# A recommendation kernel: one work order laid out from modelled arrivals, embedding copies split over two engines, grams of two batch tiles in pairs

**Profile.** How to read it: one execution, slowest core, us unless ns; L and a number is a source line. 1 busy time by engine, 2 the same in 40 slices (tenths; PEclk the granted TensorE clock), 3 DMA queues, 4 the chain that set the end, 5 groups by cost and what they waited for, 6 DMA issues and landing times.

```text
span 308.5 us, 3166 instructions
## 1 busy us (share of the span) xinstructions
PE 255.2 (83%) x1054; PEld 209.0 (68%) x1054; DVE 137.9 (45%) x216; ACT 163.3 (53%) x248; POOL 150.7 (49%) x214
## 2 busy tenths in 40 slices
PE   7097889189949599889399998479899968999995
PEld 7076668167828488778288887258688856888884
DVE  3635523425343765445644644573233323566203
ACT  4673517794777675545769579753222221464100
POOL 5888888888888888888888840000000000000000
PEclk9679999789998879957989999755555557999999
DMA  7956456546363533314534454354023302555000
GB/s 256 347 192 196 134 193 218 163 135 194 115 178 93 138 90 88 88 23 99 203 96 147 142 184 122 116 179 134 1 45 103 120 1 46 148 176 142 1 2 0
DMA packets 14694, 38.92 MB, mean 126 GB/s; under 512 B 3417, under 2 KB 4769, under 8 KB 14573
## 3 DMA queue, kind: packets, MB, share of 16 engines
q1 hardware_dynamic: 11140, 35.22, 36.8%
q0 software_dynamic: 3328, 3.41, 5.0%
q10 hardware_dynamic: 209, 0.08, 0.1%
HBM read 37.31 MB, written 1.39 MB: 125 GB/s over the span
## 4 chain that ended last, share of the span: by engine, by line
PE 43%; ACT 26%; DVE 14%; issue 14%; DMA 3%; SPq 1%; ACTq 0%; DVEq 0%
PE slot L641 32%; ACT ET L474 13%; PE slot L618 11%; ACT w_hi L455 8%; DVE w_lo L519 6%; DMA w_raw<-w 3%; DVE T L533 2%; DVE G L556 2%; ACT x_hi L467 2%; DVE x_lo L538 1%; DVE slot L584 1%; ACT X L464 1%; ACT G L485 1%; SPq L398 1%; DVE ET L544 1%
## 5 line engine op out<-in xcount | busy, mean ns | idle before, releaser
L641 PE MATMUL slot<-w_hi,x_hi 128*128 128x500 f32 (+5 forms) x256 | 111.1, 434 | 40.9 <-DVE x_lo L538 30.2
L435 POOL DMA_INDIRECT E<-emb,row_idx x104 | 115.6, 1111 | 30.0 <-POOL pace L440 26.3
L519 DVE TENSOR_TENSOR w_lo<-w_raw,w_hi 128x1000 fp32r<-128x1000 f32 (+5 forms) x64 | 76.1, 1201 | 86.0 <-ACT w_hi L455 75.7
L641 PE MATMUL slot<-w_lo,x_hi 128*128 128x500 f32 (+5 forms) x256 | 107.4, 419 | 0.0
L641 PE MATMUL slot<-w_hi,x_lo 128*128 128x500 f32 (+5 forms) x256 | 106.9, 418 | 0.0
L641 PEld LDWEIGHTS slot<-w_hi,x_hi 128*128 128x128 f32 (+2 forms) x256 | 52.9, 207 | 58.1 <-issue 46.1
L455 ACT CAST w_hi<-w_raw 128x1000 fp32r<-128x1000 f32 (+5 forms) x64 | 65.1, 1029 | 30.9 <-PE slot L641 25.4
L641 PEld LDWEIGHTS slot<-w_hi,x_lo 128*128 128x128 f32 (+2 forms) x256 | 53.0, 207 | 11.6
L641 PEld LDWEIGHTS slot<-w_lo,x_hi 128*128 128x128 f32 (+2 forms) x256 | 53.7, 210 | 9.9
L618 PEld LDWEIGHTS slot<-ET 64*128 64x128 f32 x256 | 46.0, 275 | 15.1 <-issue 10.7
L618 PE MATMUL slot<-ET 64*128 64x104 f32 x256 | 49.4, 368 | 7.9 <-DVE parked L549 3.6
(11 more groups left out here) (25 smaller groups left out, 32.6 us busy)
## 6 DMA issues: line engine op xcount, KB each, us to landing
w_raw<-w SPq DMA_DIRECT2D x26, 501.0 KB
w_raw<-w SPq DMA_DIRECT2D x26, 500.0 KB
w_raw<-w SPq DMA_DIRECT2D x4, 457.9 KB
w_raw<-w SPq DMA_DIRECT2D x4, 457.0 KB
E<-emb,row_idx POOLq DMA_INDIRECT x104
gram_dram<-G SPq DMA_DIRECT2D x4, 338.0 KB
w_all<-w SPq DMA_DIRECT2D x1, 1001.0 KB
w_raw<-w SPq DMA_DIRECT2D x2, 411.0 KB
```

The source lines that it names most:

```text
L435: nc.gpsimd.indirect_dma_start(out=E[:, k % ER, j, :], out_offset=None, in_=emb_rows, in_offset=bass.IndirectOffsetOnAxis(ap=row_idx[:, at ...
L519: nc.vector.tensor_tensor(lo, w_source(m), hi.bitcast(F32), ALU.subtract).then_inc(w_split, 1)
L641: last = nc.tensor.matmul(slot[s][:, q * BANK:q * BANK + CHUNKS[h][q][1]], x, w[:, cols], start=(first and m == 0), stop=(end and m == 2))
```

**Timings so far.**

| what | value |
|---|---|
| time, median of 3 runs | 311.56 us (311.17 to 323.23) |
| time of the profiled execution | 310.27 us |
| its span | 308.5 us |
| TensorE (PE) busy | 255.2 us, 83% |
| ScalarE (ACT) busy | 163.3 us, 53% |
| VectorE (DVE) busy | 137.9 us, 45% |
| GpSimd (POOL) busy | 150.7 us, 49% |
| granted TensorE clock, mean | 0.834 of full |

**Reference program.**

```python
N_DENSE, N_FIELDS, VOCAB, K = 13, 26, 6250, 64
field_idx = jnp.arange(N_FIELDS)
sparse_embed = emb_tables[field_idx[None, :], x_sparse]        # 512 x 26 x 64
z = sparse_embed.reshape(B, N_FIELDS * K)
gram = jnp.einsum('bik,bjk->bij', sparse_embed, sparse_embed)
iu, ju = jnp.triu_indices(N_FIELDS, k=1)
inner = gram[:, iu, ju]                                        # 325 pairs
dnn_in = jnp.concatenate([x_dense, z, inner], axis=-1)         # 2002 wide
h = jax.nn.relu(dnn_in @ w1 + b1)
out = jax.nn.sigmoid(h @ w2 + b2)
```

**Modification.** The order of work is now made by a fuller model of the engines' clocks, with a duration for each kind of work, and copies, drains and gram evictions are steps with places of their own. A step that two engines share stands once in the list. `ET` copies are split: of four fields in a group, ScalarE does half 0 of three and both halves of the fourth, VectorE half 1 of three. Grams come in rounds of four (batch tiles 0 and 1, alternating between two banks) or of four for each of tiles 2 and 3 together, alternating between partitions 0 to 63 and 64 to 127. In the second half, cell (2, 1) is parked in SBUF after its embedding tiles, so its banks serve the grams, and all four cells of batch tiles 2 and 3 can be open at once; half 0 of arrived groups is done between those of half 1. All pair-product tiles of batch tiles 2 and 3 come last.

```diff
-LEAD = 4
 WARM = 15
 GROUPS = P // 4
 PER_BANK = 4
-PER_ROUND = 2 * PER_BANK
-ROUNDS = GROUPS // PER_ROUND
+ROUNDS = GROUPS // PER_BANK
 
 
 ORDER_Z = [t for g in GROUP_ORDER for t in GROUP_TILES[g]]
...
 SLOT = {(0, 0, "all"): 0, (0, 1, "z"): 3, (1, 0, "all"): 1, (1, 1, "all"): 2, (0, 1, "inner"): 3,
-        (2, 1, "all"): 0, (3, 1, "all"): 1, (2, 0, "all"): 2, (3, 0, "all"): 0}
-AUX = 3
-ET_PARTS = [(LAST, LAST + 1), (0, 3), (3, 5), (5, 6)]
+        (2, 1, "z"): 0, (3, 1, "all"): 1, (2, 0, "all"): 2, (3, 0, "all"): 3, (2, 1, "inner"): 0}
+AUX = {0: 3, 1: 3, 2: 0, 3: 0}
+
+
+ET_PARTS = [(LAST, LAST + 1), (0, 2), (2, 4), (4, 5), (5, 6)]
+
+
+GRAM_ROUNDS = [((bt,), rnd) for bt in (0, 1) for rnd in range(ROUNDS)] + [((2, 3), rnd) for rnd in range(ROUNDS)]
 
 
 def cell_of(bt, t, h):
-    if (bt, h) == (0, 1):
-        return (0, 1, "inner" if t >= ZT else "z")
+    if (bt, h) in ((0, 1), (2, 1)):
+        return (bt, h, "inner" if t >= ZT else "z")
     return (bt, h, "all")
 
 
@@ -95,7 +98,18 @@
     return ("product", PIECE[ph, t, h], bt)
 
 
...
-    def gram(bt):
-        return [("gram", bt, rnd) for rnd in range(ROUNDS)]
+    def gram(*bts):
+        return [("gram", n) for n, r in enumerate(GRAM_ROUNDS) if r[0] == bts]
 
     todo = []
     for g in GROUP_ORDER[:-1]:
         todo += a_group(g, 0) + a_group(g, 1)
-        if g == 1:
-            todo += [("constants",)]
     p, q = a_group(GROUP_ORDER[-1], 0), a_group(GROUP_ORDER[-1], 1)
     g0, g1 = gram(0), gram(1)
-    todo += [p[0], p[1], ("park",), p[2], g0[0], p[3], g0[1], q[0], g0[2], q[1], g0[3], ("bounce", 0)]
-    todo += [q[2], g1[0], q[3], g1[1], g1[2], ("inner", 0), g1[3], ("bounce", 1)]
-    todo += inner("A", 0, 0) + inner("A", 1, 0) + [("inner", 1)] + inner("A", 0, 1) + inner("A", 1, 1)
-
-    b1 = [product("B1", t, 1, bt) for t in ORDER_Z for bt in (2, 3)]
-    g2, g3 = gram(2), gram(3)
-    todo += b1[:-4]
-    todo += [b1[-4], b1[-3], g2[0], b1[-2], g2[1], b1[-1], g2[2]]
-    todo += [g2[3], ("bounce", 2)]
-    b2 = [product("B2", t, 0, bt) for t in ORDER_Z for bt in (2, 3)]
-    early = [product("B2", t, 0, 2) for t in ORDER_Z[:3]]
-    todo += [early[0], g3[0], early[1], g3[1], early[2], g3[2], ("inner", 2)]
-    i2 = inner("B1", 1, 2)
-    todo += [i2[0], g3[3], ("bounce", 3), i2[1], i2[2]]
-    rest = [s for s in b2 if s not in early]
-    todo += rest[:6] + [("inner", 3)] + inner("B1", 1, 3) + rest[6:]
+    todo += [p[0], p[1], ("park", 0), p[2]] + g0[:2] + [p[3]] + g0[2:4] + q[:1] + g0[4:6] + q[1:2] + g0[6:]
+    todo += [("bounce", 0)] + q[2:3] + g1[:2] + q[3:] + g1[2:] + [("bounce", 1)]
+    todo += inner("A", 0, 0) + inner("A", 1, 0) + inner("A", 0, 1) + inner("A", 1, 1)
+
+    def b_group(ph, h, g):
+        return [product(ph, t, h, bt) for bt in (2, 3) for t in GROUP_TILES[g]]
+
+    for g in GROUP_ORDER[:4]:
+        todo += b_group("B1", 1, g)
+    todo += b_group("B2", 0, LAST) + b_group("B1", 1, 3) + b_group("B2", 0, 0) + b_group("B1", 1, 4)
+    todo += b_group("B2", 0, 1)
+    last = b_group("B1", 1, 5)
+    todo += last[:2] + [("park", 2)] + last[2:]
+    rest = [s for g in (2, 3, 4, 5) for s in b_group("B2", 0, g)]
+    todo += mixed(rest[:9], gram(2, 3)) + [("bounce", 2), ("bounce", 3)] + rest[9:]
+    todo += inner("B1", 1, 2) + inner("B1", 1, 3)
     todo += inner("B2", 0, 2) + inner("B2", 0, 3)
     return todo
 
 
+def et_halves(i, by):
+
+    if by == "act":
+        return (0, 1) if i == 3 else (0,)
+    return () if i == 3 else (1,)
+
+
...
-    return 5.5 + 1.25 * sum(GROUP_GATHERS[g] for _, g in ARRIVALS[:k + 1])
+    return 6.0 + 1.65 * sum(GROUP_GATHERS[g] for _, g in ARRIVALS[:k + 1])
...
+    def can_split():
+        return split < len(order) and (split < HL or order[split - HL] in freed)
+
+    def do_split():
+        nonlocal split, act, dve
+        start = max(act, freed.get(order[split - HL], 0.0) if split >= HL else 0.0)
+        emit("split", split)
+        act = start + 1.06
+        dve = max(dve, act) + 1.23
+        w_at[split] = dve
+        split += 1
+        load()
+
...
+    def background(until):
+
         while True:
+            if inners and inners[0][1] <= act + 0.2 and act < until:
+                do_inner()
+            elif evacs and evacs[0][1] <= max(act, dve) + 0.2 and min(act, dve) < until:
+                do_evac()
+            elif crossed < turned and act < until:
+                do_cross()
+            elif drains and drains[0][1] <= dve and dve < until:
+                do_drain()
+            elif turned < len(ARRIVALS) and landing(turned) <= dve + 0.6 and dve < until:
+                do_turn()
+            elif can_split() and split <= begun + 3 and freed.get(order[split - HL], 0.0) <= act and act < until:
+                do_split()
+            elif copy_ready() and act < until + late() and dve < until + 1.5 + 0.5 * late():
+                do_copy()
+            elif can_split() and freed.get(order[split - HL], 0.0) <= act and max(act, dve) < until:
+                do_split()
             else:
...
+                while turned <= k:
+                    do_turn()
+                while crossed <= k:
+                    do_cross()
+                key = (bt, GROUP_OF[t])
+            else:
+                while (bt, None) not in x_at:
+                    do_inner()
+                key = (bt, None)
+            while split <= m:
+                do_split()
+            pe = max(pe, x_at[key] + 0.1, w_at[m] + 0.1) + 1.37
...
-                    halves = (0,) if "dve" in et_engines(part) else (0, 1)
-                    for to, src in et_copies(bt, part, i, halves):
+                        act.wait_ge(gram_done, last_round(bt - 2))
+                    for h in et_halves(i, "act"):
+                        to, src = et_copy(bt, part, i, h)
                         last = nc.scalar.copy(to, src)
                     last.then_inc(et_by_act, 1)
                 if step[0] == "park":
-                    act.wait_ge(half_done, 1)
-                    nc.scalar.copy(parked[:, 0:500], slot[AUX][:, 0:500]).then_inc(parked_act, 1)
-                if step[0] == "gram":
-                    bt, rnd = step[1:]
-                    act.wait_ge(gram_done, gram_count(bt, rnd))
-                    if bt >= 2:
-                        act.wait_ge(g_stored, 16 * (bt - 1))
-                    for s in (0, 1):
-                        last = nc.scalar.copy(gram_place(bt % 2, s, rnd), gram_view(s))
+                    act.wait_ge(half_done, ENDED.index((step[1], 1, "z")) + 1)
+                    if step[1] == 2:
+                        act.wait_ge(drained, 2 * (DRAINS.index((0, 1, "inner")) + 1))
+                    nc.scalar.copy(parked[:, 0:500], slot[SLOT[step[1], 1, "z"]][:, 0:500]).then_inc(parked_act, 1)
+                if step[0] == "evac":
+                    act.wait_ge(gram_done, step[1] + 1)
+                    rnd = GRAM_ROUNDS[step[1]][1]
+                    for bt, b in gram_banks(step[1]):
+                        if bt >= 2:
+                            act.wait_ge(g_stored, 16 * (bt - 1))
+                        for s in (0, 1):
+                            last = nc.scalar.copy(gram_place(bt % 2, s, rnd), gram_view(bt, s, b))
                     last.then_inc(g_copied_act, 1)
...
+                    n = step[1]
+                    bts, rnd = GRAM_ROUNDS[n]
                     if n == 0:
                         pe.wait_ge(parked_act, 1)
                         pe.wait_ge(parked_dve, 1)
                         pe.wait_ge(et_pad_ready, 1)
-                    elif (bt, rnd) == (2, 0):
-                        pe.wait_ge(drained, 2 * (DRAINS.index((0, 1, "inner")) + 1))
-                    if n > 0:
-                        pe.wait_ge(g_copied_act, n)
-                        pe.wait_ge(g_copied_dve, n)
+                    elif (bts, rnd) == ((2, 3), 0):
+                        pe.wait_ge(parked_act, 2)
+                        pe.wait_ge(parked_dve, 2)
+                    back = 2 if len(bts) == 1 else 1
+                    if n >= back:
+                        pe.wait_ge(g_copied_act, n - back + 1)
+                        pe.wait_ge(g_copied_dve, n - back + 1)
                     if rnd == 0:
-                        pe.wait_ge(et_by_act, et_count(bt, "act"))
-                        pe.wait_ge(et_by_dve, et_count(bt, "dve"))
-                    for q in range(PER_ROUND):
-                        e = ET[64 * r:64 * r + 64, PER_ROUND * rnd + q]
-                        at = BANK * (q // PER_BANK) + (q % PER_BANK) * 4 * FIELDS
-                        last = nc.tensor.matmul(slot[AUX][:, at:at + 4 * FIELDS], e.rearrange("k s f -> k (s f)"),
-                                                e[:, :, 0:FIELDS], start=True, stop=True)
+                        pe.wait_ge(et_by_act, max(et_count(bt, "act") for bt in bts))
+                        pe.wait_ge(et_by_dve, max(et_count(bt, "dve") for bt in bts))
```

(178 more changed lines are left out.)

49 lines of the change are left out of this document (31 added, 18 removed).

**Effect.** The kernel now needs 16.5% less time.

The kernel after takes 259.23 us, the median of 4 runs (258.22 to 259.71), beside 311.37 us (308.48 to 323.23) for the kernel before; the ratio is 0.8347, with a 95% interval of 0.8283 to 0.8412. The profiled executions have spans of 257.7 and 308.5 us.

What follows compares the result with a forecast made beforehand. TensorE was taken to set the end, losing time to arrivals and its clock; gains of 7, 13, about 6 and about 6 us made about 32 us off 311 us, giving 279 us, 8 in 10 between 259 and 297 us.

Steps and rivals of the forecast that it cites:

- Half of the 26 us of clock comes back, 13 us.: From 203 to 256 us grams and products run at clock 0.50; keeping TensorE fed returns half of 26 us, 13 us.
- The last groups wait for the copies into ET; sharing them and filling gaps with half 0 wins 7 us from 178 to 203 us.: From 178 to 203 us, three eighths of ScalarE's 55 us of copies go to VectorE and B2 products fill gaps: 7 us.
- About 12 us between 95 and 153 us, by two alternating banks and earlier copies.: Alternating banks and earlier copies return about 6 us from 133 to 153 us, about 6 more in the gram stretch ahead.
- 20 us of copies on VectorE fall mostly in idle time.: Added work: some 20 us of copies into ET on VectorE, mostly in its idle time.
- The forecast's 1.84 us for a round of one tile at full clock: A gram round of eight costs 3.67 us at half clock, so about 1.84 us at full clock if it scales.
- The rival, stalls of the modelled order and a tail at half clock for 325 us,: In-order queues stall; the tail after 178 us (42 products, 8 rounds) runs at half clock, about 325 us; slower given 0.08.

**Why the forecast was right in direction and 20 us too cautious.**

The forecast was 279 us with a range from 259 to 297 us; the kernel took 259.2 us, 0.2 us inside the low end, so the range held by a hair (one of the four runs, 258.2 us, lies outside). Faster by over 2% was given 0.84 and came out.

**The main cause.** TensorE no longer spends the second half's grams at half clock. Before, from 203 to 256 us, it was busy 48.93 us at a granted clock of 0.50, which holds 24.5 us over full clock; after, the same stretch has 46.55 us at 0.97, 1.4 us over. Over the whole span the same product gives 41 us before and 11 us after, so 30 of the 50.8 us won are clock; most of the rest is less idle time. What brought the clock back is shown in part: with everything else as after and only the second half's order, cells and gram rounds put back, the kernel took 284.7 us (275.8 to 289.4), 25 us more by the median and 18 us at the low end, and the half clock came back (0.74 from 180 to 220 us, after 1.00 from 180 to 200 us and 0.94 from 200 to 230 us). In its run of 275.8 us that is some 12 us of clock, half of what the kernel before lost there; the other half was not brought back by any one part alone. Further losses lie in the first half's grams. With the evictions and drains alone put back behind their matmuls the kernel took 275.1 us (273.8 to 278.0), 16 us more; with the copies into ET alone put back on ScalarE 275.7 us (268.1 to 281.6), 16 us more by the median and 10 us at the low end. These two overlap in part: both delay the end of batch tiles 0 and 1, from 142.2 to 158.2 and 153.1 us (163.1 us before), and with both put back at once, and the copies one per step, the kernel took 277.7 us (277.3 to 291.6). With the order, the copies and the evictions put back together it took 325.7 us (314.9 to 331.5), more than the kernel before; but 24.3 us there are a wait of TensorE for the copies into ET that the kernel before does not have, so this does not show that the three make up the gain of 52 us.

Time won by product 64 is not all won at the end. With the evictions and drains put back, 16 us of delay at product 64 were 7.7 us at product 116, and grew to 16 us again where TensorE stood for weight loads that the list had put behind the grams' trips through DRAM; with the copies one per step, 6.6 us of delay at product 64 were gone at the end (258.3 us). It fits this that after the change the chain that ended last runs through the gathers up to 182 us.

How this low stretch begins shows in TensorE's record before, in slices of 2 us (busy us, count, granted clock, DMA share, GB/s):

```profile
192.00:194.00 2.00, 2.00 (x10) 1.00 0.82 244
194.00:196.00 2.00, 0.14 (x1) 1.00 0.29 38
196.00:198.00 2.00, 1.79 (x6) 0.85 0.55 208
198.00:200.00 2.00, 0.00 (x0) 0.50 0.00 0
200.00:202.00 2.00, 0.00 (x0) 0.50 0.53 162
```

From 194 to 202 us the engine was out of work for some 6 of 8 us, the clock fell to the lower of its two levels (1.2 of 2.4 GHz), and from 203 us on it stayed there for over 50 us although the engine was busy almost all the time, until the grams were over at 256 us. The Trainium skill, page "TensorE: Matmul & The Clock Gate", Part 1, says that the default state is throttled and that activity releases the throttle. The fall behind the gap agrees with that; the 50 us at 0.50 with TensorE 92% busy do not follow from it as said, and no run here shows what the chip missed in that mix.

A gap is not the only beginning. In the kernel after, TensorE was idle for 0.46 us in all from 104 to 129 us, and yet the clock was at 0.50 from 119 to 129 us:

```profile
116.00:118.00 2.00, 1.54 (x14) 1.00 0.49 108
118.00:120.00 2.00, 2.00 (x13) 0.64 0.69 251
120.00:122.00 2.00, 2.00 (x10) 0.50 0.12 25
```

The fall came in a row of 24 grams of one tile with no product between them (114.4 to 122.9 us). With the second half's order put back it fell once more without a gap, at 203 us, behind 16 grams of one tile on end. That rows of such grams bring the clock down fits these two falls, but no run changed only that.

**Point by point.**

- *"Half of the 26 us of clock comes back, 13 us."* Right in mechanism, too small: 23 us came back. The caution rested on the grams still standing between products. After, they do stand there, in rounds of both tiles, and the clock held.
- *"The last groups wait for the copies into ET; sharing them and filling gaps with half 0 wins 7 us from 178 to 203 us."* TensorE is busy 22.27 us there instead of 17.43, so 4.8 us of idle time went. But undoing the named causes did not bring it back: with half 1 wholly ahead of half 0 the kernel took 262.0 us, only 2.8 us more, and with the copies on ScalarE alone the loss lay between 95 and 155 us and not around 190 us. What differs there is the turn of the last group. Its last gather was issued at 180 us before and 182 us after; the turn began at 201.2 us before, with copies, splits and turns ahead of it in the list, and at 186.8 us after. With the copies shared in the kernel before it began at 198.6 us. No run put the turns' places back alone, so their part is not shown.
- *"About 12 us between 95 and 153 us, by two alternating banks and earlier copies."* A mis-sized term: 20.9 us were won by the 64th product. With the copies on ScalarE alone 10.9 us of that were lost again, with the evictions behind their matmuls 16 us, overlapping in part; the forecast had not priced the second at all. In the kernel before ScalarE stood 41.1 us and VectorE 32.2 us in front of unfinished grams, with weight splits behind them in the same list; after it is 13.0 and 4.5 us.
- *"20 us of copies on VectorE fall mostly in idle time."* Right: VectorE's busy time rose by 22.8 us to 160.7 us, and sharing the copies in the kernel before, with nothing else changed, still made it 17 us faster (294.5 us, 285.2 to 302.4; 18 us at the low ends).
- *The paired grams* had no term of their own. A round of eight fell to 1.16 us, and with four grams of one tile behind four of the other it was 1.64 us at full clock; yet that kernel took 260.7 us, only 1.5 us more, since 5.6 us more of busy time were met by 4.9 us less of idle time. The forecast's 1.84 us for a round of one tile at full clock was a little low: such a round took 2.03 us at 112 us in the kernel before.
- *The rival, stalls of the modelled order and a tail at half clock for 325 us,* did not come: the clock from 203 us on was 0.97. Its price was too low for the kernel before: it counted 42 products behind 178 us, where the trace before has 53 (41 behind 203 us), which at half clock would give some 350 us. With the order, the copies and the evictions put back in the new list, 325.7 us and a longest wait of 15.7 us for copies show that stalls of a list can make it that slow.

**What stays open.** Which part of the second half's order keeps the clock up was not taken apart further. It is neither the alternation inside a round nor the order of the two halves; left are the joint rounds behind all of half 1, in which at most four grams of one tile stand on end, the four open cells and the pair products at the very end. The kernel before varies from 299 to 323 us with the clock it is granted, so the size of each single part is good to some 5 us at best.

**What to carry to other kernels.**

Multiply the busy time of a stretch by the granted clock before pricing it: here 53 us that looked 92% busy held 24 us to be won. Where engines go through one list in order, a step that waits for another engine belongs at the place where its input will be ready, not behind the instruction that makes it: moving evictions and drains back cost 16 us here, a part of it because weight loads moved with them, so look at what else a new list moves. Undo each part of a large change by itself before crediting it: of six parts tested here, three were worth 1 to 3 us or nothing, and two of the large ones overlapped.

**What the runs showed of the hardware.**

Eight grams of 64 rows take 1.16 us when neighbours use partitions 0 to 63 and 64 to 127 in turn, and 1.64 us when four of one half follow four of the other: 1.4 times. Eight of one half on end take 2.03 us (first half of the kernel after, also at a clock of 1.00), 1.75 times. The Trainium skill, page "TensorEngine Tiling (Array Packing)", section "Theoretical Speedup", gives up to 2 times for a contraction of 64 rows or fewer; the trace agrees in direction and stays under that.

The granted clock can stay at 0.50 for over 50 us with TensorE busy 48.93 of 53 us in a mix of products and grams of one tile, while the same kind of mix in the first half of the kernel after ran at 1.00 from 96 to 118 us. It can also fall with TensorE hardly idle: in that same kernel at 119 us, in a row of 24 grams of one tile. The runs here do not settle what decides it.
